# A three-layer cross network: the tables' vector made on TensorE, and the loads and splits of the first slabs in another order

### Which function is being tuned?

```python
def _cin_layer(x0, x, kernel):
    W = kernel.reshape(m, h_prev, kernel.shape[1])
    return jnp.einsum('bmd,bhd,mho->bod', x0, x, W)
x = x0                              # (2048, 32, 32) float32
for k in (k1, k2, k3):              # (1024, 32), (1024, 128), (4096, 64)
    x = _cin_layer(x0, x, k)
    finals.append(jnp.sum(x, axis=-1))
logit = jnp.concatenate(finals, axis=-1) @ kf      # kf (224, 1)
```

### What does the change do?

v is no longer made by VectorE and GpSimd (multiply k3 by kf, then reduce) but by TensorE: k3 comes in another layout, (k3's parity and H2) on the partitions, in four parts, and 16 small matmuls with a padded kf accumulate v transposed; it is copied, turned by a matmul with a stacked identity, and copied to its place. k3 and k2 are loaded into the buffers of slab 3 instead of a product buffer. SyncE stores one copy of T and ScalarE the other; SyncE loads the columns of slab 0's first half behind that store. u of slab 1, which was loaded ahead of T's store, is loaded with v of slab 1 behind the gathers, and the chunks of slab 2 just ahead of both. SyncE no longer waits for the gathers' landing. The splits of slabs 0 and 1 go to VectorE and the one of slab 2 ahead of the loop; w's half for k1 is added on GpSimd. The matmuls on idle data are 8 and 8 instead of 32 and 12, and TensorE's order in slab 0 is other.

```diff
--- before.py
+++ after.py
...
+K3_PARTS = 4
...
+def last_of(kf3):
+    kz = np.zeros((P, 3 * M), np.float32)
+    kz[0:H2, M] = kz[H2:, M + 1] = kf3
+    kz[:, 2 * M:] = np.tile(np.eye(M, dtype=np.float32), (Q, 1))
+    return kz
...
-        k3s = prod[1][:, 0:2, :].rearrange("h t n -> h (t n)")[:, 0:(M + 1) * H2].rearrange("h (m o) -> h m o", o=H2)
-        k3kf = prod[1][:, 2, :].rearrange("h (m o) -> h m o", o=H2)
-        k2s = prod[1][:, 3, 0:M * G]
+        k3s = us[NBUF - 1][:].rearrange("p (k h) -> p k h", h=H1)
+        k2s = vs[NBUF - 1][:, 0:M * G]
+        kzs = sb("kzs", [P, 3 * M])
+        vts = sb("vts", [P, H1])
...
+        vt_ps, v_ps = acc[0][1][:, 0:H1], acc[1][1][:, 0:M]
         t_ps = [acc[0][1][2 * M * n:2 * M * n + M + 1, :] for n in range(2)]
...
+        def store_t(engine, copy):
+            engine.dma_start(whole[copy * M:(copy + 1) * M, :].rearrange("p (copy n) -> p copy n", copy=2),
+                             ts[0:M, :].rearrange("p (one n) -> p one n", one=1).to_broadcast([M, 2, M * G])
+                             ).then_inc(t_out, 16)
...
-            for half in range(2):
-                sp.dma_start(k3s[:, K3_HALVES[half], :], k3f[:, K3_HALVES[half], :]).then_inc(k3_in[half], 16)
+            for n in range(K3_PARTS):
+                ks = slice(n * K3_COUNT, (n + 1) * K3_COUNT)
+                sp.dma_start(k3s[:, ks, :], k3p[:, ks, :]).then_inc(k3_in[n], 16)
             sp.dma_start(k2s, k2t).then_inc(k2_in, 16)
-            sp.dma_start(pick32[:], pick).then_inc(pick_in, 16)
             load_xc(0, 0)
-            for half in (1, 0):
-                for r, x in ((us, u_rows), (vs, v_rows)):
-                    sp.dma_start(r[0][:, pair(half)], rows_of(x, 0, P, SLAB, half * PAIR, PAIR)
-                                 ).then_inc(first_in[half], 16)
-                if half == 1:
-                    sp.dma_start(k1s[:], k1g).then_inc(k1_in, 16)
-                    sp.dma_start(fixs[:], fixes).then_inc(fix_in, 16)
+            sp.dma_start(k1s[:], k1g).then_inc(k1_in, 16)
+            for r, x in ((us, u_rows), (vs, v_rows)):
+                sp.dma_start(r[0][:, pair(1)], rows_of(x, 0, P, SLAB, PAIR, PAIR)).then_inc(first_in[1], 16)
+            sp.dma_start(fixs[:], fixes).then_inc(fix_in, 16)
             load_xc(1, 1)
-            sp.dma_start(us[1][:], rows_of(u_rows, 1, P, SLAB)).then_inc(uv_in[1], 16)
+            sp.wait_ge(ts_ready, 2)
+            store_t(sp, 0)
+            for r, x in ((us, u_rows), (vs, v_rows)):
+                sp.dma_start(r[0][:, pair(0)], rows_of(x, 0, P, SLAB, 0, PAIR)).then_inc(first_in[0], 16)
             sp.wait_ge(t_out, 32)
...
             sp.dma_start(tr[:, UW, :], table(*FIRST[UW][::-1])).then_inc(t_first_in, 16)
             sp.dma_start(tl[:, WW, :], table(*FIRST[WW])).then_inc(t_last_in, 16)
             sp.dma_start(tr[:, WW, :], table(*FIRST[WW][::-1])).then_inc(t_last_in, 16)
-            sp.wait_ge(t_first_in, 16 * 4)
-            sp.wait_ge(t_last_in, 16 * 4)
-            sp.dma_start(vs[1][:], rows_of(v_rows, 1, P, SLAB)).then_inc(uv_in[1], 16)
-            for s in range(2, NBUF):
-                load_xc(s, s)
-                load(s, s)
+            load_xc(2, 2)
+            load(1, 1)
+            load(2, 2)
+            load_xc(3, 3)
+            load(3, 3)
             def fetch(s, n):
-                sp.wait_ge(split_ready, s - NBUF + 1)
+                if isinstance(s, int) and s < NBUF + 2:
+                    sp.wait_ge(first_split, s - NBUF + 1)
+                else:
+                    sp.wait_ge(split_ready, s - NBUF - 1)
                 load_xc(s, n)
...
+            act.dma_start(kzs[:], kz).then_inc(kz_in, 16)
             act.dma_start(vk[:, M:M + 1], kf[M:M + H1, :]).then_inc(kf2_in, 16)
             act.dma_start(kf1[:], bass.AP(tensor=kf.tensor, offset=0, ap=[[0, CHUNKS], [1, M], [1, 1]])
                           ).then_inc(kf1_in, 16)
+            act.dma_start(pick32[:], pick).then_inc(pick_in, 16)
             act.wait_ge(xc_in[0], 16)
             split_high(0, 0, 0)
             split_mid(0, 0)
             act.wait_ge(t_ready, 1)
             nc.scalar.copy(ts[:, CHUNK:], t_ps[1]).then_inc(ts_ready, 1)
             act.wait_ge(ts_ready, 2)
-            for copy in range(2):
-                act.dma_start(whole[copy * M:(copy + 1) * M, :].rearrange("p (copy n) -> p copy n", copy=2),
-                              ts[0:M, :].rearrange("p (one n) -> p one n", one=1).to_broadcast([M, 2, M * G])
-                              ).then_inc(t_out, 16)
+            store_t(act, 1)
             act.wait_ge(rot_ready, 1)
             square_w(0, 0, 0)
-            act.wait_ge(products_ready, 2)
-            square_w(0, 0, 1)
             act.wait_ge(xc_in[1], 16)
             split_high(1, 1, 1)
-            split_mid(1, 1)
             act.wait_ge(t_out, 32)
             act.dma_start(tl[:, VW, :], table(*FIRST[VW])).then_inc(t_first_in, 16)
             act.dma_start(tr[:, VW, :], table(*FIRST[VW][::-1])).then_inc(t_first_in, 16)
+            act.wait_ge(products_ready, 2)
+            square_w(0, 0, 1)
+            split_mid(1, 1)
             act.dma_start(tl[:, UV, :], table(*FIRST[UV])).then_inc(t_last_in, 16)
             act.dma_start(tr[:, UV, :], table(*FIRST[UV][::-1])).then_inc(t_last_in, 16)
             act.wait_ge(cleared, 1)
             act.dma_start(wf[quad(1), :], ts[M:M + 1, :]).then_inc(lin_in, 16)
             for half in range(2):
                 act.wait_ge(first_in[half], 32)
+            act.wait_ge(xc_in[2], 16)
+            split_high(2, 0, 2)
             square_fields(0, 0, 0)
             place_fields(0, 0)
+            split_mid(2, 0)
             act.wait_ge(kf1_in, 16)
...
         @block.gpsimd
         def _(pool):
-            pool.wait_ge(k3_in[0], 16)
-            pool.wait_ge(k3_in[1], 16)
-            nc.gpsimd.tensor_tensor(k3kf[:, POOL_V, :], k3s[:, 1 + POOL_V.start:1 + M, :],
-                                    k3s[:, 0:1, :].to_broadcast([H1, M // 4, H2]), ALU.mult).then_inc(k3kf_last, 1)
...
-            split_rest(0, 0, 0)
-            for half in (1, 0):
-                pool.wait_ge(first_in[half], 32)
-                multiply_uv(0, 0, half)
-            split_rest(1, 1, 1)
+            pool.wait_ge(k1_in, 16)
+            nc.gpsimd.tensor_tensor(w[:, :, 0:G], k1s[:, 0:TILES, :], k1s[:, TILES:2 * TILES, :], ALU.add
+                                    ).then_inc(w_ready[0], 1)
+            pool.wait_ge(first_in[1], 32)
+            multiply_uv(0, 0, 1)
+            pool.wait_ge(first_in[0], 32)
+            multiply_uv(0, 0, 0)
             pool.wait_ge(t_out, 32)
             pool.dma_start(td[:], bass.AP(tensor=t_tab.tensor, offset=0,
                                           ap=[[(WRAP + 1) * G, M], [1, G]])).then_inc(td_in, 16)
+            split_rest(2, 0, 2)
             pool.wait_ge(wf_ready[1], 1)
...
-            for n, ms in enumerate((slice(0, M // 2), slice(M // 2, POOL_V.start))):
-                dve.wait_ge(k3_in[n], 16)
-                nc.vector.tensor_tensor(k3kf[:, ms, :], k3s[:, 1 + ms.start:1 + ms.stop, :],
-                                        k3s[:, 0:1, :].to_broadcast([H1, ms.stop - ms.start, H2]), ALU.mult
-                                        ).then_inc(k3kf_ready, 1)
-                dve.wait_ge(k3kf_ready, n + 1)
-                nc.vector.tensor_reduce(vk[:, ms], k3kf[:, ms, :], AX.X, ALU.add).then_inc(v_ready, 1)
-            dve.wait_ge(k3kf_last, 1)
-            nc.vector.tensor_reduce(vk[:, POOL_V], k3kf[:, POOL_V, :], AX.X, ALU.add).then_inc(v_ready, 1)
-            dve.wait_ge(pick_in, 16)
-            nc.vector.tensor_copy(picks[:], pick32[:]).then_inc(picks_ready, 1)
+            dve.wait_ge(vt_ready, 1)
+            nc.vector.tensor_copy(vts[:], vt_ps).then_inc(vts_ready, 1)
+            dve.wait_ge(v_done, 1)
+            nc.vector.tensor_copy(vk[:, 0:M], v_ps).then_inc(v_ready, 1)
+            def split_low(s):
+                dve.wait_ge(high_ready, s + 1)
+                nc.vector.tensor_tensor(low[s][:], xc[s][:], split[s][:, 0, :], ALU.subtract).then_inc(low_ready, 1)
+            def split_last(s):
+                dve.wait_ge(mid_ready, s + 1)
+                nc.vector.tensor_tensor(split[s][:, 2, :], low[s][:], split[s][:, 1, :], ALU.subtract
+                                        ).then_inc(first_split, 1)
...
+            split_low(0)
             dve.wait_ge(t_ready, 1)
             nc.vector.tensor_copy(ts[:, 0:CHUNK], t_ps[0]).then_inc(ts_ready, 1)
+            split_last(0)
+            dve.wait_ge(pick_in, 16)
+            nc.vector.tensor_copy(picks[:], pick32[:]).then_inc(picks_ready, 1)
+            halve(0, k1s[HALFWAY, VW, :], 1)
             dve.wait_ge(rot_ready, 1)
             multiply_w(0, 0, 0, (1,))
-            dve.wait_ge(k1_in, 16)
-            add_tables(0, slice(0, TILES), k1s[:, 0:TILES, :], k1s[:, TILES:2 * TILES, :])
-            halve(0, k1s[HALFWAY, VW, :], 1)
```

(59 more changed lines are left out.)

### What does the profiler show before the change?

The page is one execution under the profiler, slowest core; times in us unless marked ns, Lnnn a source line. Parts: engine busy times, 40 slices in busy tenths (PEclk is TensorE's granted clock), DMA queues, the critical chain, the costliest instruction groups (busy, mean ns, idle before and its releaser), DMA issues.

```text
span 317.8 us, 7690 instructions
## 1 busy us (share of the span) xinstructions
PE 301.8 (95%) x3016; PEld 83.4 (26%) x3016; DVE 200.8 (63%) x221; ACT 183.4 (58%) x195; POOL 227.1 (71%) x134
## 2 busy tenths in 40 slices
PE   8669399999999999999999999999999999999996
PEld 3223022222222222222222222222222222222221
DVE  4491674656667776666666777666666667776631
ACT  1233565656666776666665677666665666776611
POOL 1480895777778878777777787887777778878700
PEclk9998879999999999999999999999999999999999
DMA  6945999999999998777887888878787788710010
GB/s 222 405 169 186 400 371 375 371 346 366 370 342 313 329 345 312 300 296 263 292 297 286 288 313 330 313 311 281 290 296 283 267 295 317 285 35 16 19 35 1
DMA packets 18233, 86.85 MB, mean 273 GB/s; under 512 B 3756, under 2 KB 4012, under 8 KB 9260
## 3 DMA queue, kind: packets, MB, share of 16 engines
q1 hardware_dynamic: 15640, 77.68, 65.3%
q10 hardware_dynamic: 2548, 8.99, 10.2%
q0 software_dynamic: 32, 0.00, 0.0%
HBM read 86.12 MB, written 0.53 MB: 273 GB/s over the span
## 4 chain that ended last, share of the span: by engine, by line
PE 86%; DMA 9%; SPq 2%; ACT 1%; DVE 0%; POOL 0%; issue 0%; ACTq 0%; POOLq 0%
PE acc L534 69%; PE acc L540 10%; PE rot L517 7%; DMA v<-v_rows 4%; DMA xc<-x_chunks 3%; DMA t_tab<-ts 2%; DMA tr<-t_tab 1%; POOL low L360 0%; SPq L199 0%; SPq L216 0%; DVE xy L459 0%; DVE sums L461 0%; ACT ysb L274 0%; SPq L217 0%; SPq L215 0%
## 5 line engine op out<-in xcount | busy, mean ns | idle before, releaser
L534 PE MATMUL acc<-prod,w 128*32 128x512 f32 x2048 | 229.2, 598 | 0.2 <-DVE prod L453 0.2
L354 POOL TENSOR_TENSOR prod<-u,v 128x1024 f32<-128x1024 f32 x64 | 151.9, 2393 | 40.6 <-PE acc L540 31.4
L534 PEld LDWEIGHTS acc<-prod,w 128*32 128x32 f32 x2048 | 63.2, 110 | 148.0 <-issue 145.8
L459 DVE TENSOR_TENSOR xy<-acc,ysb 128x512 f32<-128x512 f32 x32 | 22.1, 692 | 94.3 <-ACT ysb L274 94.3
L453 DVE TENSOR_TENSOR prod<-rot,u 128x1024 f32<-128x1024 f32 x64 | 77.8, 1216 | 4.3 <-PE rot L517 4.0
L251 ACT ACTIVATE prod<-rot 128x1024 f32<-128x1024 f32 x64 | 65.6, 1025 | 22.0 <-DVE prod L453 17.4
L453 DVE TENSOR_TENSOR prod<-rot,v 128x1024 f32<-128x1024 f32 x64 | 77.8, 1215 | 0.0
L274 ACT ACTIVATE ysb<-acc,kf 128x512 f32<-128x512 f32 x32 | 22.0, 687 | 76.3 <-PE acc L540 76.3
L255 ACT ACTIVATE feat<-u 128x2048 f32<-128x2048 f32 x32 | 61.1, 1908 | 3.5 <-issue 3.5
L362 POOL TENSOR_TENSOR split<-low,split 128x512 bf16<-128x512 f32 x32 | 37.2, 1162 | 23.7 <-ACT split L269 23.0
L360 POOL TENSOR_TENSOR low<-xc,split 128x512 f32<-128x512 f32 x32 | 37.5, 1171 | 3.5 <-ACT split L265 3.4
(11 more groups left out here) (33 smaller groups left out, 20.3 us busy)
## 6 DMA issues: line engine op xcount, KB each, us to landing
u<-u_rows SPq DMA_DIRECT2D x31, 1024.0 KB, 4.9
v<-v_rows SPq DMA_DIRECT2D x31, 1024.0 KB, 6.9
xc<-x_chunks SPq DMA_DIRECT2D x32, 256.0 KB, 7.3
feat<-u_rows ACTq DMA_DIRECT2D x32, 256.0 KB, 3.2
u<-u_rows SPq DMA_DIRECT2D x2, 512.0 KB, 7.4
v<-v_rows SPq DMA_DIRECT2D x2, 512.0 KB, 9.2
prod<-k3f SPq DMA_DIRECT2D x1, 544.0 KB, 4.1
prod<-k3f SPq DMA_DIRECT2D x1, 512.0 KB, 5.7
```

What stands on the lines that cost most here:

```text
L354: nc.gpsimd.tensor_tensor(prod[p][:, UV, pair(half)], us[n][:, pair(half)], vs[n][:, pair(half)], ALU.mult).then_inc(uv_ready, 2)
L459: nc.vector.tensor_tensor(xy[p][:], acc[p][0][:], ysb[p][:], ALU.mult).then_inc(xy_ready, 1)
L534: nc.tensor.matmul(acc[p][h][quad(c), :], w[:, t, h * G:(h + 1) * G], prod[p][:, t, chunk(c)], start=(t == first), stop=False, skip_group_ ...
```

### How fast was the old version?

| what | value |
|---|---|
| time, median of 3 runs | 318.47 us (318.35 to 319.84) |
| the profiled execution: its own time, its span | 319.61 us, 317.8 us |
| TensorE busy | 301.8 us, 95% of the span |
| GpSimd, VectorE, ScalarE busy | 227.1, 200.8, 183.4 us |
| TensorE busy in 0-10, 10-20, 20-30, 30-40, 40-50 us | 8.72, 5.39, 8.74, 4.42, 9.90 us |
| TensorE busy from 50 to 300 us | 250.0 us of 250 |
| DMA rate in 10-20, 20-30, 30-40 us | 366, 98, 388 GB/s |

### What was predicted before the run?

It took TensorE to run without a break from slab 2's rotation, so only that start could move: 40.1 to 34.7 us, 5.4 us gained, about 313 us. It predicted 312.8 us, range 309.0 to 316.3 us.

### What happened to the run time?

The edit saved 1.4% of the run time.

The kernel after takes 314.75 us (median of 4 runs, 314.40 to 315.14), the kernel before 319.15 us on the same chip (4 runs). The ratio is 0.9862, with a 95% interval from 0.9826 to 0.9897: 4.4 us less.

The account below looks back on a forecast made before the run.

Parts of the forecast that it names:

- the end of the copy: Before T's store: the copy of T's second half, at 13.54 us before, was put at about 12.5 us.
- the end of the store: Store of T, with 2 MB no longer standing ahead of it: predicted to end at about 17 us.
- the start of the loads: Behind the gathers: the load of slab 1, whole, was predicted to start at about 20.3 us.
- v of slab 1: Load behind the gathers: 1.25 MB more at 388 GB/s, 3.2 us, and issues 0.7 us; there at about 29.9 us.
- the rotation: Start of slab 2 on TensorE: four products of 1.2 us each bring it to about 34.7 us, from 40.10 us.
- 3 us of gathers: Between T's store and slab 1's load: the four gathers were said to take the issuing queue 3 us.
- What it credited to the load: Start of slab 2's rotation: 40.1 - 34.7 = 5.4 us gained, along the path through slab 1's load and products.
- the splits would be done in time: Before the rotation of slab 2: the splits of slab 2 were said to be done by about 34.7 us.
- The moment it named: Rotation of slab 2, at 40.10 us before: TensorE was said to run without a break from it on.
- The clock: TensorE in slab 1: still at a lowered clock, with nothing of the steady part changed; no separate size.
- v on TensorE: Before T: two multiplies and three reductions on VectorE and a GpSimd multiply removed; TensorE makes v; copy at about 12.5 us.
- The way to the slow side: Gathers land late behind slab 0's first halves, slab 1's products end at 41.5 us: 320 us; slower by over 0.5%, chance 0.06.

### Why was the prediction right?

The prediction was 312.8 us (309.0 to 316.3); 314.75 us were measured. It forecast 5.7 us less than before, and 4.4 us came, 1.38%.

**Main cause.** TensorE runs without a gap from the rotation of slab 3 on, and 267.0 us remain from there to the end of the span in both kernels. That start moved from 50.81 to 45.79 us, the whole difference of the spans (317.8 and 312.8 us). It moved because the rotation of slab 2 came 4.8 us earlier, at 35.31 us, and that has two causes. The split of slab 2 is made ahead of GpSimd's products of slab 1 and not behind them (3.2 us); and slab 1 is loaded sooner, because T is stored ahead of 2 MB of loads and SyncE does not wait for the gathers (1.7 us). Taken out of the changed kernel one at a time, each is missed: with the split put back into the loop the kernel took 319.79 us, with the wait for the gathers put back 317.75 us, with the 2 MB (slab 0's first halves and u of slab 1) put back ahead of T 318.00 us. In this last kernel the rotation of slab 2 came 4.3 us later. Only 1.6 us of that are the late load, by which the products ended later. The rest came through ScalarE, which issued the transfer of slab 0's fields 3.2 us later, so that TensorE's last matmuls of slab 0 waited for it.

**What the two parts need.** The split alone, in the kernel before, gave 318.85 us against 319.59 us, which the interval hardly tells from nothing. The split and the new order of loads together, in the kernel before, made it slower, 331.50 us: four gathers from ScalarE's queue landed late. So, by that kernel's trace, a third part is needed, ScalarE's order, in which it issues its gathers as soon as T has landed. No run changed that order alone, and none tested by themselves the move of the splits of slabs 0 and 1 to VectorE, of w's sum to GpSimd, or TensorE's order in slab 0. The shares of 3.2 and 1.7 us are read from the traces of the kernels before and after, and the runs with one part do not add up to them: the split alone put 1.2 us on the load of v behind it, and of the 5.0 us that the split cost when it was put back, 1.9 us arose in slab 0, which that edit doesn't touch.

**The sum's links.** The prediction went from T's copy to its store, the gathers, the load of slab 1, its products and the rotation of slab 2, and each link was near: the end of the copy 12.5 us (12.5 measured), the end of the store 17 us (17.8), the start of the loads 20.3 us (20.8), v of slab 1 29.9 us (first used at 30.5), the rotation 34.7 us (35.3). Two small steps in it do not add up: 17 us and 3 us of gathers are 20.0 us, not 20.3 us, and 318.5 us less 5.4 us are 313.1 us, not 312.8 us. The rotation's 0.6 us and the last 0.3 us are most of the 1.3 us by which the gain fell short.

**What it credited to the load.** It subtracted 34.7 from 40.1 us as if the load had set both. Before the change the products ended at 36.87 us, and the split of slab 2, behind GpSimd's own products, at 40.04 us was last. The load brought 1.7 us and the split 3.2 us. That the splits would be done in time was said in half a sentence and had no price. Here the number was better than the reason: the same subtraction would have promised 5.4 us to the kernel that has all but the split, and that one gained nothing (319.79 us).

**The moment it named.** The rotation of slab 2 sets the end only if the next one doesn't wait. In the kernel after, TensorE ended slab 1 and waited 0.4 us for the split of slab 3, behind GpSimd's products of slab 2, whose v came 14.8 us after its issue. And slab 1 does not always take the same time: the kernel with v made the old way started the rotation of slab 2 at 37.24 us, 1.9 us later than the changed kernel, and that of slab 3 only 0.3 us later (46.12 us), as it ran slab 1 at the full clock in 8.9 us. That rotation 2 and the end moved by nearly the same 5 us was partly luck.

**The clock.** The prediction had slab 1 at a lowered clock, and it was, in part: its rotation took 1.47 us at 35.31 us (granted clock 0.50), where 0.83 us is the time at the full 2.4 GHz, and from 38 us on the granted clock was 1.00. Before, TensorE had stood still from 34.4 to 40.1 us and its granted clock was 0.50 (1.2 GHz) from 38 to 44 us; slab 1 took 10.7 us. After, it took 10.5 us: the 64 matmuls with its products took 7.6 us instead of 8.3 us, and the new wait took 0.4 us back.

**v on TensorE.** The prediction counted the removed multiplies and reductions on the way to T's earlier copy. The median shows no gain from them: with v made on VectorE and GpSimd as before, the changed kernel took 314.92 us (ratio 0.9871 [0.9802, 0.9939]). It stored T 0.9 us later, but ran slab 1 faster by 1.6 us, so what v's new way is worth at an equal clock stays open. In the kernel before T had waited for ScalarE, whose copy at 13.54 us stood behind the split of slab 0, while VectorE's half was copied by 12.6 us. The copy on ScalarE began 1.6 us earlier after the change: 1.1 us because slab 0's chunks were there sooner (first used at 9.88 instead of 10.99 us), and 0.5 us because VectorE and not GpSimd makes its part of the split.

**The way to the slow side.** The prediction saw it in kind, gathers landing late behind loads, and put 320 us on it. The changed kernel escapes it. With the split and the new load order put into the kernel before, and ScalarE's order left as it was, it happened: four gathers were issued from 25.7 us behind 6.5 MB, one of them landed only at 41.7 us, and the kernel took 331.50 us. In the changed kernel ScalarE issues its gathers as soon as T has landed, from 17.8 us, ahead of its remaining work for slab 0.

Open: why some of the kernels scatter over 3 to 4 us (315.89 to 320.12 us in ten runs with the 2 MB ahead of T, 317.28 to 320.07 us with the split alone) while four runs of the changed kernel lie within 0.8 us. One execution of each was recorded, so what the slower ones waited for isn't shown.

### What carries over to other kernels?

Ahead of a stage that TensorE fills, list every wait that ends near its first steps, with the time at which it ends, and not only the one that the sum follows. Here the split, the products and the squares of the fields followed each other within a few us; whoever removes the last one gains only as far as the next, and a part that is not in the sum can carry most of the gain. Measure the stage by the start from which TensorE has no gap; span less this start was the same 267 us in eight kernels. When a wait is removed from one queue's stream, look at what other engines' queues issue late: here a small transfer issued behind megabytes landed 15.5 us after its issue, and 2.6 us where the loads waited for it.

### What did the runs show of the hardware that was not expected?

A small VectorE copy waited for GpSimd's whole operation. In the timeline of the kernel after (GpSimd's product of slab 0, and a 32x32 copy on VectorE that started just behind it):

```profile
12.88 2.34 POOL L369 TENSOR_TENSOR prod<-u,v 128x1024 f32<-128x1024 f32 x1 [2.18 <-DMA v<-v_rows]
...
13.00 2.26 DVE L447 COPY w<-k1s 32x32 f32<-32x32 f32 x1
```

The copy ended at 15.26 us, with GpSimd's 15.22 us. Where it started first, at 13.09 us against GpSimd's 13.13 us (the kernel with the split back in the loop), it took 0.18 us. In the kernel before, a copy of this size at 19.88 us took 1.08 us and ended at 20.96 us, behind a GpSimd operation that ended at 20.92 us. VectorE's large products, one of whose inputs is in PSUM, were not held: they took 1.21 to 1.23 us beside GpSimd's products of slab 1 as without them. The Trainium skill ("SBUF — State Buffer", section "SBUF: two separate sides") says that GpSimd and those VectorE operations that use a two-port mode or have both inputs in SBUF share a pair of ports, which whichever starts first holds for its whole instruction; these durations agree.

The other queue was no way past a load. The four gathers on ScalarE's queue in the 331.50 us kernel took up to 15.5 us behind SyncE's loads, and one occupied the issuing queue for 7.21 us, where such an issue took 0.5 to 0.8 us in the kernel after. The Trainium skill ("DMA: Bandwidth & Descriptors", section "Issuing engines are not separate DMA queues") says that transfers of all issuing engines run on the same 16 engines and interleave; the trace agrees.

The granted clock of a stretch can be recorded too high. In the kernel after it is 1.00 from 10 to 20 us, yet the 12 matmuls of the rotation of slab 0 took 1.47 us at 13.02 us, as at the rotation of slab 2, where 0.50 is recorded, and 0.83 us in the kernel before at 14.88 us. Three of the other kernels record 0.50 to 0.53 from 10 to 20 us for a rotation of the same 1.47 us. Durations of the same matmuls are the surer sign.
